# A state-space scan kernel: softplus moved to ScalarE and TensorE, and another order of the sums of y

### What does this kernel compute?

```python
dbl = jnp.einsum('bkdl,kcd->bkcl', xs, x_proj_W)          # four directions k
dts, Bmat, Cmat = jnp.split(dbl, [R, R + N], axis=2)
delta = jax.nn.softplus(jnp.einsum('bkrl,kdr->bkdl', dts, dt_W) + dt_b[None, :, :, None])
...
def step(h, inp):
    d, u, Bv, Cv = inp
    dA = jnp.exp(d[..., None] * A)
    h = h * dA + (d * u)[..., None] * Bv[:, :, None, :]
    return (h, jnp.einsum('bkdn,bkn->bkd', h, Cv))
```

### What was edited?

- Softplus was max(z, ln s) plus ln(1 + s + relu(e - s)) - ln(1 + s) plus w*exp(-w/2) with w = min(e, s), e = exp(-|z|), s = 1/256, on ScalarE, VectorE and GpSimd. Now ScalarE makes six tiles: relu(z), ln(1 + s + relu(e - s)), and m, m^2/2 and m^3/3 with m = min(e, s) as three exponentials of one tile r = relu(|z| + ln s); TensorE adds these five and the constant -ln(1 + s) in the accumulator `s_ps` through the identity or its negative; ScalarE copies the result to `st`.
- delta*u (`prep_du`) moves from GpSimd to VectorE, between the first scan input of the next round and scan 7.
- Half a scan input moves from VectorE to GpSimd, which now does three of 128x896 a round; the load of `wb` has one more row of B (14 instead of 13 rows of 448 for each partition).
- TensorE sums y in four groups a round, four column tiles each, instead of eight groups of two, and the sums of y come first in its order; z and the B and C rows are made one round earlier.
- The chunks of a unit are written out in place of a partly looped form.

```diff
-                prep_z(T, 2) ... sum_states(T, -1, 6), sum_states(T, -1, 7) ... prep_bc(T, 2)
...
+def prep_delta(T, off):                       # TensorE
+    t = T.t(off)
+    pe.wait_ge(dt_s, done(3, t, 2))
+    pe.wait_ge(dt_u, done(1, t - 1))
+    pe.matmul(S, neg_log[:], ones[:, 0:1].to_broadcast([P, CH]), start=True, stop=False)
+    pe.matmul(S, ident[:], dq[:], start=False, stop=False)
+    pe.matmul(S, ident[:], dr[:], start=False, stop=False)
+    pe.matmul(S, ident[:], de[:], start=False, stop=False)
+    pe.matmul(S, neg_ident[:], dm[:], start=False, stop=False)
+    pe.matmul(S, ident[:], da[:], start=False, stop=True).then_inc(dt_mm, 1)
...
 def body(T):                                   # TensorE
     spread_b(T, 0, 1)
+    sum_states(T, -1, 2)
+    sum_states(T, -1, 3)
     spread_b(T, 0, 2)
     if T.i == 0: tail_mean(v, T.c, T)
     if T.i == 2: conv(v1, T.c, (0, 1, 2), T)
+    sum_states(T, 0, 0)
     spread_b(T, 1, 0)
+    prep_delta(T, 2)
     if T.i == 1: tail_var(v, T)
     if T.i == 2: conv(v1, T.c, (3, 4, 5), T)
     if T.i == 3: tail_out(v, T)
+    sum_states(T, 0, 1)
     m_read(T)
     x_made(T)
+    prep_z(T, 3)
+    prep_bc(T, 3)
...
 def body(T):                                   # ScalarE
     decay(T, 0, 2)
-    prep_z(T, 2)
+    prep_bc(T, 2)
+    prep_ln(T, 2)
+    prep_near(T, 2, 1)
     decay(T, 0, 3)
-    prep_over(T, 2)
     carry(T, 0)
...
     decay(T, 0, 4)
-    prep_bc(T, 2)
+    prep_near(T, 2, 2)
+    prep_near(T, 2, 3)
     decay(T, 0, 5)
     carry(T, 1)
-    prep_ln(T, 2)
     decay(T, 0, 6)
...
     decay(T, 0, 7)
     carry(T, 2)
+    prep_delta(T, 2)
     decay(T, 1, 0)
+    prep_z(T, 3)
     decay(T, 1, 1)
     carry(T, 3)
+    prep_over(T, 3)
+    prep_far(T, 3)
...
+act.activation(to[:], da[:], ACT.Exp, bias=near_bias[:, n - 1:n], scale=-float(n)).then_inc(dt_s, 1)
...
 def body(T):                                   # GpSimd
     product(T, 0)
     scan_input(T, 0)
     product(T, 1)
     scan_input(T, 1)
     product(T, 2)
+    scan_input(T, 2)
     product(T, 3)
-    prep_w(T, 2)
     product(T, 4)
-    prep_delta(T, 2)
-    prep_du(T, 2)
     product(T, 5)
...
 def product(T, s):
-    pool.wait_ge(y_mm, done(PAIRS, T.t(), s - 4))
+    pool.wait_ge(y_mm, done(NK, T.t(), s // 2 - 2))
...
 def body(T):                                   # VectorE
     scan(T, 3)
-    prep_min(T, 2)
     scan(T, 4)
     scan(T, 5)
-    prep_sum(T, 2)
...
     scan(T, 6)
     scan_input(T, 1, 0)
+    prep_du(T, 2)
     scan(T, 7)
...
 def spread(T, off):                            # SyncE
-    src = bc_dram[p:p + 1].rearrange("o (k j) l -> o j k l", j=NJ)[:, j, NK - 1:, :]
-    sp.dma_start(at[:, BL:CN + NK, :], src.to_broadcast([DG, NK + 1, CH])).then_inc(w, 16)
+    src = bc_dram[p:p + 1].rearrange("o (k j) l -> o j k l", j=NJ)[:, j, NK - 2:, :]
+    sp.dma_start(at[:, BL:CN + NK, :], src.to_broadcast([DG, NK + 2, CH])).then_inc(w, 16)
...
 def body(T):                                   # SyncE
     spread(T, 1)
+    keep(T, 2)
     if T.i == 3 and T.c == 5:
         load_conv((T.u + 2) % UNITS)
     if T.i == 3:
         store_tail(v, T.u, T.c, T.par())
-    keep(T, 2)
```

More of the change, by code:

```diff
@@ L16 @@
+import math
 from contextlib import ExitStack
@@ L187, in build @@
             dv_s = rated("dv_s", NK - 1)
-            dp_s = rated("dp_s", 2)
+            dp_s = rated("dp_s", 3)
             e_s = rated("e_s", PAIRS)
@@ L201, in build @@
             dt_over = rated("dt_over", 1)
-            dt_min = rated("dt_min", 1)
+            dt_r = rated("dt_r", 1)
+            dt_s = rated("dt_s", 3)
             dt_ln = rated("dt_ln", 1)
-            dt_w = rated("dt_w", 1)
-            dt_q = rated("dt_q", 1)
-            dt_p = rated("dt_p", 1)
+            dt_mm = rated("dt_mm", 1)
             dt_d = rated("dt_d", 1)
@@ L641, in build @@
             dq = sb("dq", [P, CH], scope=s)
-            dw = sb("dw", [P, CH], scope=s)
+            de = sb("de", [P, CH], scope=s)
             sg = sb("sg", [P, CH], scope=s)
@@ L650, in build @@
             one_small = sb("one_small", [P, 1], scope=s)
+            neg_ident = sb("neg_ident", [P, P], scope=s)
+            neg_log = sb("neg_log", [P, P], scope=s)
+            dm = sb("dm", [P, CH], scope=s)
+            near_bias = sb("near_bias", [P, 3], scope=s)
             ex = s.enter_context(nc.psum_tensor("ex", [P, 2, 1024], F32))
@@ L653, in build, with __init__ @@
             m_ps = s.enter_context(nc.psum_tensor("m_ps", [P, 512], F32))
-            e_ps = s.enter_context(nc.psum_tensor("e_ps", [P, 512], F32))
+            s_ps = s.enter_context(nc.psum_tensor("s_ps", [P, 512], F32))
             d_ps = s.enter_context(nc.psum_tensor("d_ps", [P, 512], F32))
-            Y, M, E = y_ps[:, 0:CH], m_ps[:, 0:CH], e_ps[:, 0:CH]
+            Y, M, S = y_ps[:, 0:CH], m_ps[:, 0:CH], s_ps[:, 0:CH]
             block = s.enter_context(nc.Block())
-            DL, DU, BL, CN = 0, NG, 2 * NG, 2 * NG + 1
+            DL, DU, BL, CN = 0, NG, 2 * NG, 2 * NG + 2
             class Turn:
[L663 to L666, removed]
+                def __init__(self, u, i, a):
+                    self.u, self.i, self.c, self.n = u, i, a, i * NC + a
+                    self.last = a == NC - 1
                 def t(self, off=0):
-                    n = self.u * ROUNDS + (self.i * NC + self.a + off)
-                    return n if self.c2 is None else n + self.c2 * 2
+                    return self.u * ROUNDS + (self.n + off)
                 def half(self, off=0):
-                    n = self.u * (ROUNDS // 2) + (self.i * NC + self.a + off) // 2
-                    return n if self.c2 is None else n + self.c2
+                    return self.u * (ROUNDS // 2) + (self.n + off) // 2
                 def par(self, off=0):
-                    return (self.i * NC + self.a + off) % 2
+                    return (self.n + off) % 2
                 def q(self, off=0):
-                    if self.c2 is not None:
-                        return ORDER[self.i]
-                    return ORDER[(self.i + (self.a + off) // NC) % K]
+                    return ORDER[(self.n + off) // NC % K]
                 def chunk(self, off=0):
-                    if self.c2 is not None:
-                        return self.c + off
-                    return (self.a + off) % NC
+                    return (self.n + off) % NC
             def turns(eng, body):
@@ L691, in turns @@
                     for i in range(K):
[L692 to L696, removed]
+                        for a in range(NC):
                             body(Turn(u, i, a))
@@ L764, in body @@
                     spread(T, 1)
-                    if T.i == 3 and T.a == 5:
+                    keep(T, 2)
+                    if T.i == 3 and T.c == 5:
                         sp.wait_ge(cv_mm, done(1, (T.u + 1) * NC + (NC - 1)))
@@ L794, in spread_b, with sum_states @@
                               start=True, stop=True).then_inc(bb_mm, 1)
-                def sum_states(T, off, s):
-                    pe.wait_ge(p_s, done(PAIRS, T.t(off), s))
-                    if s < 2:
+                def sum_states(T, off, k):
+                    pe.wait_ge(p_s, done(PAIRS, T.t(off), 2 * k + 1))
+                    if k == 0:
                         pe.wait_ge(yev, done(1, T.t(off - 1)))
[L801 to L804, removed]
+                    for g in range(NG):
+                        mm = pe.matmul(y_ps[g * DG:(g + 1) * DG, 0:CH], sum_n[:],
+                                       prod[:, (2 * k + g // 2) % 4, g % 2, :],
+                                       start=(k == 0), stop=(k == NK - 1), tile_position=(0, g * DG))
                     mm.then_inc(y_mm, 1)
+                def prep_delta(T, off):
[8 more added lines that the diff above has]
+                    pe.matmul(S, ident[:], da[:], start=False, stop=True).then_inc(dt_mm, 1)
                 def prep_z(T, off):
@@ L852, in m_read @@
                 def m_read(T):
-                    v, c = T.u * NC, T.c
+                    v = T.u * NC + T.c
+                    pe.wait_ge(bc_f, done(1, T.t(2)))
                     if T.i == 0:
-                        pe.wait_ge(l_yc, done(1, v + c - 1))
-                        pe.wait_ge(l_bo, done(1, v - 1))
+                        pe.wait_ge(l_yc, done(1, v))
                     if T.i == 1:
-                        pe.wait_ge(l_ln, done(1, v + c - 1))
-                        pe.wait_ge(l_yc, done(1, v + (NC - 1)))
+                        pe.wait_ge(l_ln, done(1, v))
                     if T.i == 2:
-                        pe.wait_ge(cv_e, done(1, v + NC + c - 1))
-                        pe.wait_ge(l_ln, done(1, v + (NC - 1)))
+                        pe.wait_ge(cv_e, done(1, v + NC))
                     if T.i == 3:
-                        pe.wait_ge(l_bo, done(1, v + c - 1))
-                        pe.wait_ge(cv_e, done(1, v + NC + (NC - 1)))
+                        pe.wait_ge(l_bo, done(1, v))
```

(128 more changed lines are left out.)

46 lines of the change are left out of this document (9 added, 37 removed).

### What does the profiler show before the change?

The page is one execution under the profiler, slowest core; times in us unless marked ns, Lnnn a source line. Parts: engine busy times, 40 slices in busy tenths (PEclk is TensorE's granted clock), DMA queues, the critical chain, the costliest instruction groups (busy, mean ns, idle before and its releaser), DMA issues. The chain is left out here.

```text
span 27421.7 us, 290943 instructions
## 1 busy us (share of the span) xinstructions
PE 21834.4 (80%) x55856; PEld 5999.8 (22%) x55856; DVE 23276.7 (85%) x15613; ACT 14845.8 (54%) x28754; POOL 20974.6 (76%) x12348
## 2 busy tenths in 40 slices
PE   9999999877777777777777777777777777777778
PEld 3444444311111111111111111111111111111113
DVE  4444444499999999999999999999999999999995
ACT  2222222366666666666666666666666666666665
POOL 0000000299999999999999999999999999999995
PEclk9999999877777777777767777777777777777778
DMA  0000000176766767667677676766767667676675
GB/s 17 21 18 14 14 14 15 47 152 150 151 150 150 151 150 151 151 150 151 150 151 150 150 152 149 151 151 150 151 149 151 151 150 151 150 151 150 151 151 134
DMA packets 1992044, 3400.92 MB, mean 124 GB/s; under 512 B 156984, under 2 KB 1981816, under 8 KB 1981952
## 3 DMA queue, kind: packets, MB, share of 16 engines
q1 hardware_dynamic: 1990656, 3386.61, 56.5%
HBM read 2842.64 MB, written 543.20 MB: 123 GB/s over the span
## 5 line engine op out<-in xcount | busy, mean ns | idle before, releaser
L1188 DVE TENSOR_TENSOR_SCAN hb<-ex,hb 128x898 f32<-128x898 f32 x7168 | 14304.8, 2017 | 2.9 <-issue 1.8
L1096 POOL TENSOR_TENSOR prod<-hb,wb 128x896 f32<-128x896 f32 x7168 | 13725.6, 1926 | 713.2 <-DVE hb L1188 477.0
L959 ACT ACTIVATE ex<-wb,A 128x448 f32<-128x448 f32 x14340 | 8557.9, 628 | 7318.0 <-DVE hb L1188 6767.0
L803 PE MATMUL y_ps<-prod,sum_n 128*32 128x448 f32 x28704 | 7894.7, 759 | 4321.8 <-POOL prod L1096 3700.3
L1196 DVE TENSOR_TENSOR hb<-wb,d_ps 128x1792 f32<-128x1792 f32 x2689 | 5388.3, 2004 | 356.9 <-DMA wb<-scratch_bc 178.6
L793 PE MATMUL d_ps<-bcs,sel_b 32*128 32x448 f32 x5378 | 3954.9, 826 | 958.9 <-DVE hb L1196 853.5
L547 POOL TENSOR_TENSOR xh<-xc,rs 128x448 f32<-128x448 f32 x112 | 142.5, 1294 | 5111.0 <-ACT rs L500 5111.0
L1106 POOL TENSOR_TENSOR hb<-wb 128x896 f32<-128x896 f32 x1792 | 3738.2, 2086 | 0.0
L803 PEld LDWEIGHTS y_ps<-prod,sum_n 128*32 128x32 f32 x28704 | 1058.7, 125 | 10088.9 <-POOL prod L1096 7268.7
L516 ACT ACTIVATE pex<-pp 112x448 f32<-112x448 f32 x1568 | 851.6, 543 | 3609.2 <-PE pp L384 3575.0
L584 DVE TENSOR_TENSOR acc<-acc,pex 112x448 f32<-112x448 f32 x1512 | 959.6, 635 | 2047.2 <-ACT pex L516 2037.2
(11 more groups left out here) (146 smaller groups left out, 17875.8 us busy)
## 6 DMA issues: line engine op xcount, KB each, us to landing
wb<-scratch_dl SPq DMA_DIRECT2D x3588, 448.0 KB, 7.5
wb<-scratch_bc SPq DMA_DIRECT2D x3588, 280.0 KB, 11.8
scratch_dl<-st SPq DMA_DIRECT2D x898, 448.0 KB, 2.7
scratch_bc<-bcs SPq DMA_DIRECT2D x898, 56.0 KB, 2.5
xc_pad<-scratch_xn SPq DMA_DIRECT2D x34, 841.0 KB, 17.5
xc_pad<-scratch_xn SPq DMA_DIRECT2D x34, 840.8 KB, 19.9
xg<-in_x SPq DMA_DIRECT2D x9, 3136.0 KB, 10.2
scratch_xn<-xnp SPq DMA_DIRECT2D x8, 3364.0 KB, 9.5
```

What stands on the lines that cost most here:

```text
L803: mm = pe.matmul(y_ps[g * DG:(g + 1) * DG, 0:CH], sum_n[:], prod[:, s % 4, i, :], start=(s < 2), stop=(s >= PAIRS - 2), tile_position=(0, ...
L959: ins = act.activation(ex[:, s % 2, 512 * i + 63 * (1 - i):512 * i + 63 * (1 - i) + CH], wb[:, T.par(off), DL + g, :], ACT.Exp, scale=A[:, ...
L1096: pool.tensor_tensor(prod[:, s % 4, :, :], state(k)[:, g:g + 2, :], wb[:, T.par(), CN + k:CN + k + 1, :].to_broadcast([P, 2, CH]), ALU.mult)\
L1188: dve.tensor_tensor_scan(o, a, o, 0.0, ALU.mult, ALU.add).then_inc(h_s, 1)
```

### How fast was the old version?

| what | value |
|---|---|
| median of 3 runs | 27,427.68 us (27,388.51 to 27,437.12) |
| the profiled execution, its span | 27,423.58 us, 27,421.7 us |
| busy over the span: PE, DVE, ACT, POOL | 80%, 85%, 54%, 76% |
| 5,600 to 27,000 us, inside the scan stage: PE, DVE, ACT, POOL busy | 16,193, 20,736, 13,225, 20,457 of 21,400 us |
| the same stretch: granted TensorE clock, DMA share | 0.71, 0.70 |
| scans (L1188), VectorE | 7168 of 2017 ns |
| scan inputs on VectorE (L1196) and on GpSimd (L1106) | 2689 of 2004 ns, 1792 of 2086 ns |
| softplus steps on GpSimd (L1112, L1122, L1127) | three a round, 1.13 us each |
| softplus steps on VectorE (L1203, L1207) | two a round, 600 and 658 ns |
| rounds in which the load of `wb` came last for ScalarE's decay | 300, 330 us of waiting together |

### Did it help?

The edit cost 8.5% of the run time.

The changed kernel takes 29,741.67 us (median of 4 runs, 29,723.67 to 29,748.26) against 27,426.18 us: 1.0846 times the time before, 95% interval 1.0827 to 1.0865, or 2,315 us more. Shared over the 896 rounds of the scan stage this is 2.6 us a round.

A forecast was written before the change was run, and what follows sets the result against it. The prediction took the loop through the load of `wb`, 24.0 us, as the bound; 24.0 + 0.2 - 0.1 + 0.1 was given as 24.15 to 24.3 us a round against 24.01, hence 27,550 us, between 26,900 and 28,300.

The forecast's parts named there:

- what stands behind the chain: TensorE: the second sum of y waits behind six adds, making product 6 about 1 us late on a third of rounds.
- The chain's own length: TensorE: six accumulating products of 128x448 in a row, 1.86 us each at low clock, 1.02 at high, some 5 to 9 us.
- The relief: Scan stage: VectorE does 1.6 us less a round and GpSimd 1.3 us less; both could go round in about 22.8 us.
- The loop through the load: Scan stage, between issues of the `wb` load: a fourteenth row and `prep_du` lengthen it from 22.3 to 24.0 us.
- The reload of `xc_pad`: Scan stage: 1.68 MB once in 28 rounds, some 8 us, nothing left to absorb it, about 0.2 us a round.
- the term of -0.1: In the sum for a scan round: 0.1 us taken off, with no source named.
- Pairing the sums of y: TensorE: pairing the sums saves it time, which is not what binds; no size given.

### Why was the prediction wrong?

The forecast was a slower kernel, by 0.4% (27,550 us, between 26,900 and 28,300); it became slower by 8.5%, and the time, 29,741.67 us, lies 1,440 us above the range. The way was right, the reason was not: what made the kernel 1,658 us slower is not what the forecast counted.

The main cause: six adding products that hold TensorE for about 7 us (12407.02 to 12414.24 in one round of direction 1) were put ahead of three products that ScalarE or VectorE wait for in the same round (a round is one of the 896 repeats of the scan stage), the variance, the second half of the convolution and the output product (the tail products; each belongs to one of the four directions of the scan, and direction 0 has none of them there). With these put ahead of the chain, and nothing else changed, the kernel took 28,083.92 us in place of 29,741.67: 1,658 of the 2,315 us. Their readers' waits fell from 1,435.9, 1,281.9 and 1,157.1 us to 29.7, 344.1 and 53.4 us. The Trainium skill has the rule behind it ("TensorE: Matmul & The Clock Gate", section "Step-by-step: what each phase is for"): matmuls stay in program order, only their weight loads are pulled ahead. The trace agrees: in that round the variance ran at 12414.07, behind the chain, though its input was there at 12403.06.

- **The step that failed: what stands behind the chain.** Of what waits behind the chain, the prediction followed only the second sum of y and product 6, about 1 us late on a third of the rounds, and put 0.1 us a round into the sum. The tail products stand in the same place, and their readers sit in the middle of ScalarE's and VectorE's rounds, with decays, the copy of delta and scans behind them. Putting them ahead measured 1.85 us a round (1,658 us over 896 rounds) where the term said 0.1: 2.6, 2.1 and 2.7 us in directions 1, 2 and 3, and nothing in direction 0.
- **The chain's own length was right.** 5 to 9 us were forecast, 4.8 to 7.8 us measured, 6.4 us on average. With the tail products first, the kernel with the full chain took 28,084 us; with the old order and two of the six adds it took 28,030 us.
- **The relief was real, and the changed kernel shows nothing of it.** VectorE was forecast to be relieved by 1.6 us a round and GpSimd by 1.3 us. Their busy share in the scan stage fell from 97% and 96% to 82% (19,251 and 19,165 of 23,400 us), over mean rounds of 24.14 and 26.72 us that is 1.4 and 1.2 us less work a round; both wait instead. With the tail products first and the load at thirteen rows, the rounds of direction 0 took 23.41 us against 24.15 us before, so some of it comes out there.
- **The loop through the load was right, sized a little low.** The loop runs from the issue of the load of `wb` through the first scan input, du (delta*u), scan 7 and product 7 to the next issue. Forecast was 24.0 us, 17.4 us of it the load; measured were 24.5 us on average in direction 0, 17.8 us of it the load. Taking only the fourteenth row out of the load again, on top of the tail products first (GpSimd then read another row of B in its place), gave 585 us.
- **The reload of `xc_pad`** was put at 0.2 us a round, for want of slack, and that was right. It falls into the next load of `wb`; in the changed kernel that round takes 32.99 us on average and the one ahead of it 27.41 us, which is 5.6 us once in 28 rounds, 0.2 us a round. Issued early again, with the tail products first, it gave 128 us, 0.14 us a round.
- **The sum does not follow from its own words.** 1 us on a third of the rounds is 0.3 us a round and not 0.1, 8 us once in 28 rounds is 0.3 and not 0.2, and the term of -0.1 is given no source. Added up as worded the forecast would be some 370 us higher, still inside the range, so this is not where it failed.
- **Not foreseen: TensorE's wait for ScalarE ahead of the product for B and C**, 2,786 us in all. Moving that product took the wait away and gave 639 us alone, but 52 us once the tails were in front. So it costs where the tails are late, and next to nothing by itself.
- **Pairing the sums of y** saved TensorE time, as forecast (their products' busy time went from 7,894.7 to 4,989.7 us), and did not bind.
- **TensorE's clock is not the cause.** Between 8,000 and 27,000 us it was granted at 0.72 in the changed kernel (0.71 before) and at 0.78 with the tail products first. But with two adds in place of six it was 0.68, and that kernel took 28,030 us.

The order of the tail products and the fourteenth row account for 2,242 of the 2,315 us: both undone together gave 27,499.3 us. The rest, 73 us, was not traced to a cause. In that kernel the rounds are 0.7 and 0.2 us shorter than before in directions 0 and 1, and 0.7 and 0.5 us longer in directions 2 and 3, so gains and losses remain in it that nearly cancel. Neither du on VectorE, inside the loop, nor the loop written out in place of partly looped chunks was tried alone.

### What carries over to other kernels?

When work is added to an engine that has time to spare, list what stands behind it in that engine's order and who waits for it, not only the engine's share: a chain of six to seven microseconds on an engine with room cost two to three microseconds in three rounds of four, through readers further on. Put results that others wait for in mid-round ahead of a long chain that is due only at the round's end. And work out the loop that runs through the buffers (load, first use, last use, next load) before taking work off the busiest engine: here it stood at 22.3 us under a round of 24.0 us, and one row more and one operation inside it brought it to 24.5 us.

### What did the runs show of the hardware that was not expected?

TensorE's granted clock differed between two kernels of the same instructions in another order. Between 8,000 and 27,000 us, in the changed kernel, then with the tail products first, then with two adds in place of six (PE busy, PEld, DVE, ACT, POOL, clock, DMA share, GB/s):

```profile
8000.00:27000.00 19000.00, 14923.96 (x41630) 4615.18 (x41629) 15628.05 (x9597) 11992.24 (x23651) 15555.47 (x8179) 0.72 0.68 145
```

```profile
8000.00:27000.00 19000.00, 14698.14 (x44642) 4647.94 (x44642) 16711.40 (x10313) 13018.76 (x25377) 16688.02 (x8778) 0.78 0.73 156
```

```profile
8000.00:27000.00 19000.00, 13914.62 (x38570) 3608.25 (x38573) 16748.61 (x10322) 12925.88 (x25398) 16675.02 (x8785) 0.68 0.73 156
```

The clock went from 0.72 to 0.78 with the order alone. In one round of direction 1 (12407.02 to 12414.24) it was granted at 0.50, which is 1.2 GHz, during the first three adds (1.70 to 1.86 us each) and at 1.00, which is 2.4 GHz, during the last two (0.92 us each). Why the order moves the clock is not shown: shorter rounds alone do not explain it, as the kernel with two adds has rounds as short at 0.68 and the kernel before at 0.71. A small part of the gain of the reordering may be the clock's, as no run holds it fixed.

Four column tiles work at once: in the changed kernel the eight instructions of a group (four tiles) for one sum of y took 0.96 us at the higher clock, and the kernel before needed 0.95 us for the four of a group of two tiles (the first line is of the changed kernel, the second of the kernel before):

```profile
12414.92 0.96 PE L795 MATMUL y_ps<-prod,sum_n 128*32 128x448 f32 x8
```

```profile
15023.90 0.95 PE L803 MATMUL y_ps<-prod,sum_n 128*32 128x448 f32 x4
```

The Trainium skill describes this ("TensorEngine Tiling (Array Packing)", section "Tiling Modes"): with 128 rows and 32 columns there are four tiles, which work independently. The trace agrees.
